# Token means and roots spread over the partitions by a product on TensorE in place of a DRAM round trip

**Profiler page.** How to read it: one execution, slowest core, us unless ns; L and a number is a source line. 1 busy time by engine, 2 the same in 40 slices (tenths; PEclk the granted TensorE clock), 3 DMA queues, 4 the chain that set the end, 5 groups by cost and what they waited for, 6 DMA issues and landing times.

```text
span 649.5 us, 7659 instructions; the slowest of 8 cores (586.9 to 649.5 us)
## 1 busy us (share of the span) xinstructions
PE 579.0 (89%) x2947; PEld 513.2 (79%) x2947; DVE 301.7 (46%) x656; ACT 222.7 (34%) x384; POOL 159.8 (25%) x85
## 2 busy tenths in 40 slices
PE   3889899989789779999999589869995999689998
PEld 2556565566679759999999489859995999689997
DVE  4879958354666443245352245235512444045411
ACT  0324334351441115665443243131432432232431
POOL 1131111014455302234544032133010331033000
PEclk9789979997999978888888678988885788768999
DMA  8995945459788753221205520221213030210201
GB/s 200 291 295 148 225 119 140 98 116 285 197 259 260 203 170 110 73 74 37 67 14 23 82 75 1 12 51 38 75 1 63 0 105 8 33 30 1 75 2 37
DMA packets 43218, 66.44 MB, mean 102 GB/s; under 512 B 10902, under 2 KB 38766, under 8 KB 42158
## 3 DMA queue, kind: packets, MB, share of 16 engines
q1 hardware_dynamic: 37103, 59.37, 35.0%
q0 software_dynamic: 1120, 4.82, 3.0%
q10 hardware_dynamic: 4959, 1.77, 2.2%
HBM read 46.62 MB, written 19.33 MB: 102 GB/s over the span
## 4 chain that ended last, share of the span: by engine, by line
PE 61%; DMA 20%; DVE 7%; POOL 4%; SPq 3%; ACT 3%; issue 3%; ACTq 0%; DVEq 0%; POOLq 0%
PE bank L580 10%; PE bank L581 10%; PE bank L582 10%; PE bank L606 9%; DMA r_scr<-rr 5%; DMA MB<-r_scr 5%; PE bank L773 4%; PE bank L775 4%; PE bank L774 4%; PE bank L793 3%; SPq L369 3%; DMA x_scr<-CX 2%; PE bank L885 2%; DMA q_scr<-AQ 2%; POOL G L521 2%
## 5 line engine op out<-in xcount | busy, mean ns | idle before, releaser
L606 PE MATMUL bank<-XS,DW 96*120 96x392 f32 x256 | 101.1, 540 | 3.6 <-ACT AQ L1026 2.9
L1198 ACT ACTIVATE S<-bank,b 128x392 f32<-128x392 f32 x48 | 28.1, 586 | 146.3 <-PE bank L582 112.6
L606 PEld LDWEIGHTS bank<-XS,DW 96*120 96x120 f32 x256 | 47.9, 198 | 36.6 <-issue 8.0
L1026 ACT ACTIVATE AQ<-bank,bias,scale 120x392 f32<-120x392 f32 x64 | 42.6, 677 | 86.7 <-PE bank L606 56.4
L580 PE MATMUL bank<-XRH,W1H 128*128 128x392 f32 x144 | 54.0, 375 | 13.7 <-DVE XRL L1561 10.1
L543 POOL TENSOR_TENSOR rk<-kn,nhalf 128x16 f32<-128x16 f32 (+3 forms) x16 | 43.4, 2726 | 66.6 <-DVE kn L1528 66.6
L773 PE MATMUL bank<-WKVH,XH 128*128 128x384 f32 (+1 forms) x150 | 55.8, 372 | 0.1
L580 PE MATMUL bank<-SH,W2H 128*128 128x392 f32 x144 | 55.2, 383 | 0.0
L775 PE MATMUL bank<-WKVH,XL 128*128 128x384 f32 (+1 forms) x150 | 54.8, 365 | 0.0
L774 PE MATMUL bank<-WKVL,XH 128*128 128x384 f32 (+1 forms) x150 | 54.8, 365 | 0.0
L581 PE MATMUL bank<-XRL,W1H 128*128 128x392 f32 x144 | 53.7, 373 | 0.0
(11 more groups left out here) (178 smaller groups left out, 1172.1 us busy)
## 6 DMA issues: line engine op xcount, KB each, us to landing
XS<-in_xs SPq DMA_DIRECT2D x7, 1218.0 KB, 8.3
q_scr<-AQ SPq DMA_DIRECT2D x32, 147.0 KB, 4.2
CQ<-q_scr SPq DMA_DIRECT2D x8, 588.0 KB, 7.6
CX<-in_xt SPq DMA_DIRECT2D x8, 588.0 KB, 5.3
x_scr<-CX SPq DMA_DIRECT2D x8, 588.0 KB, 6.5
X<-x_scr SPq DMA_DIRECT2D x7, 576.0 KB, 4.0
pair_scr<-VKO SPq DMA_DIRECT2D x32, 101.1 KB
V<-v_scr SPq DMA_DIRECT2D x4, 588.0 KB
```

The lines of the kernel that those rows point to most:

```text
L606: last = mm(bank[(2 * g + h) % 3][0:MO, 0:CT].rearrange("p (r w) -> p r w", w=WK), DW[:, 2 * g + dx, :], xs[:, h * HALF:(h + 1) * HALF, dx ...
L1026: fn(AQ[:, g % AQ_SLOTS, h * CT:(h + 1) * CT], bank[(2 * g + h) % 3][0:MO, 0:CT], ACT.Identity, bias=bias0[:, g:g + 1], scale=scale0[:, g: ...
L1198: fn(S[:, j % 2, :], bank[j % 2][:, 0:T], ACT.Silu, bias=b1[:, j:j + 1]).then_inc(s["s_s"], 1)
```

**Timings so far.**

| what | value |
|---|---|
| time, median of 3 runs (lowest, highest) | 644.76 us (644.69, 646.96) |
| the profiled execution: span of its slowest core, core 7 | 649.5 us |
| spans of cores 0 to 3 | 586.9, 599.1, 595.5, 606.8 us |
| spans of cores 4 to 7 | 643.4, 640.8, 647.8, 649.5 us |
| mean granted TensorE clock, median of cores 0 to 3 and of 4 to 7 | 0.946, 0.874 |
| core 7, busy: PE, DVE, ACT, POOL | 579.0, 301.7, 222.7, 159.8 us |
| core 7, PE busy between 335 and 575 us | 207.7 us of 240 |
| core 6, PE busy between 335 and 575 us | 218.0 us of 240 |
| chain of waits, core 7: PE; `r_scr<-rr`; `MB<-r_scr` | 61%; 5%; 5% of the span |

**Computes.**

```python
def _L1_conv_ref(x, qkv_w, proj_w, proj_b, ln_g, ln_b, fc1_w, fc1_b, fc2_w, fc2_b):
    xs = jnp.transpose(x, (0, 2, 3, 1)).reshape(B, L, Cc)
    mu = jnp.mean(xs, axis=-1, keepdims=True)
    var = jnp.mean((xs - mu) ** 2, axis=-1, keepdims=True)
    xn = (xs - mu) / jnp.sqrt(var + EPS) * ln_g + ln_b
    mid = jax.nn.silu(xn @ fc1_w + fc1_b) @ fc2_w + fc2_b
    qkv = (xs @ qkv_w) ...            # q, k, v by heads
    q = q / norm(q);  k = k / norm(k)
    attn = einsum('bhld,bhle->bhde', k, v)
    o = 0.5 * v + 1.0 / math.pi * einsum('bhld,bhde->bhle', q, attn)
    o = o / norm(o) + mid
    return o @ proj_w + proj_b

x = x + _L0_conv_ref(_gn(x), ...)
x = x + _L1_conv_ref(_gn(x), ...)
```

**Modification.** The mean is copied beside the root as before. GpSimd then multiplies the identity, 98 x 98, by each of the 8 columns of `rr`, which gives 8 diagonal blocks `DG` (98 x 2 x 4 x 98, f32; it lies where MH and ML lie). TensorE multiplies a 98 x 128 block of ones with the 392 columns of either half, into two PSUM banks, and ScalarE copies these to `RB` and `MB`. The DRAM buffer and the three transfers per tile are gone. In the tile loop the product stands ahead of `turn_o` at step 5; for the first tile it stands ahead of the first queries, and the order of `norm_affine(0)` and the third query copy is swapped.

```diff
-    r_d = scratch("r_scr", (2, SUB, TS))
+        ones = sb("ones", [P, P], at=list(top))
+        DG = sb("DG", [TS, 2, SUB, TS], at=list(at))
...
+            pool.memset(ones[:, :], 1.0).then_inc(s["ones_s"], 1)
+            pool.wait_ge(s["ident_ld"], 16)
...
             def token_rs(n):
                 pool.wait_ge(s["rve_s"], n + 1)
                 pool.tensor_tensor(rr[:, 0, :], rve[:, :], nhalf[0:TS, 0:SUB], ALU.pow).then_inc(s["rr_s"], 1)
+                pool.wait_ge(s["rr_s"], n + 1)
+                after(pool, "pj", n - 1)
+                pool.tensor_tensor(DG[:, :, :, :].rearrange("p a u t -> p (a u) t"),
+                                   ident[0:TS, 0:TS].unsqueeze(1).to_broadcast([TS, 2 * SUB, TS]),
+                                   rr[:, :, :].rearrange("p a u -> p (a u)").unsqueeze(2).to_broadcast([TS, 2 * SUB, TS]),
+                                   ALU.mult).then_inc(s["dg_s"], 1)
...
+            def spread_roots(n, banks):
+                pe.wait_ge(s["dg_s"], n + 1)
+                for i, p in enumerate(banks):
+                    mm(bank[p][:, 0:T], ones[0:TS, :], DG[:, i, :, :].rearrange("p u t -> p (u t)"),
+                       start=True, stop=True).then_inc(s["sp_mm"], 1)
...
                 for k in range(KC):
+                    if k > 0 and not last:
+                        pe.wait_ge(s["mr_s"], 2 * (n + 1) + k)
                     for u in range(SUB):
...
                 fc1(n, 0)
+                if first:
+                    pe.wait_ge(s["mr_s"], 2)
                 fc1(n, 1)
...
                     if i == 5 and not last:
+                        pe.wait_ge(s["q_ev"], (n + 1) * KC + 2)
+                        pe.wait_ge(s["qq"], (n + 1) * KC + 2)
+                        spread_roots(n + 1, (6, 7))
                         turn_o(n, last)
...
+            pe.wait_ge(s["ones_s"], 1)
+            key_bank_free(1)
+            spread_roots(0, (7, 1))
             query_first()
...
-            def roots_out(n):
-                act.wait_ge(s["rr_s"], n + 1)
-                act.dma_start(r_d.rearrange("a u p -> p a u"), rr[:, :, :], allow_slow_non_contiguous=True).then_inc(s["r_st"], 16)
-
-            def roots_spread(n):
-                act.wait_ge(s["r_st"], n * 16 + 16)
+            def take_roots(n, banks):
+                after(act, "xsr", n)
                 for i, rows in enumerate((RB, MB)):
-                    act.dma_start(rows[:, :], r_d[i:i + 1].rearrange("o u p -> o (u p)").to_broadcast([P, T])).then_inc(s["r_ld"], 16)
+                    act.wait_ge(s["sp_mm"], 2 * n + i + 1)
+                    fn(rows[:, :], bank[banks[i]][:, 0:T], ACT.Copy).then_inc(s["mr_s"], 1)
...
-                    if (t, u) == (KVT - 1, 2):
-                        roots_out(0)
                     values_out(t, u)
-                    if (t, u) == (KVT - 1, 3):
-                        roots_spread(0)
...
                 silu(n, 6)
                 if not last:
-                    roots_out(n + 1)
                     query_out(n + 1, 1)
                     query_out(n + 1, 2)
+                    take_roots(n + 1, (6, 7))
                     if first:
                         attended_h(n)
-                    roots_spread(n + 1)
                 silu(n, 7)
...
-            for o in range(KC):
-                query_out(0, o, (4, 2, 5))
+            take_roots(0, (7, 1))
+            query_out(0, 0, (4, 2, 5))
+            query_out(0, 1, (4, 2, 5))
             norm_affine(0)
+            query_out(0, 2, (4, 2, 5))
...
             def scale_x(n):
-                dve.wait_ge(s["r_ld"], n * 32 + 32)
+                dve.wait_ge(s["mr_s"], n * 2 + 2)
```

More of the change, by code:

```diff
@@ L265, in build @@
             kxs kxh kxl k_mm v_mm k_sq k_ev v_ev k_red k_rs k_hat v1_st0 v1_st1 at_mm ab_s
-            x_ld v_ld y_ld y_st xh xl xt_mm bn_s ag_s rve_s rr_s r_st r_ld xsm xsr xaf xrh xrl
+            x_ld v_ld y_ld y_st xh xl xt_mm bn_s ag_s rve_s rr_s ones_s dg_s sp_mm mr_s xsm xsr xaf xrh xrl
             q_mm q_ev qq qs_mm qn_s rq_s qa_mm o_sc o_mx o_sq o_red ro_s o_fin ot_mm
```

**Effect.** The edit saved 6.0% of the run time.

The kernel after takes 604.26 us (median of 4 runs, 600.65 to 614.04), before it took 645.86 us in the four runs timed beside it: 41.6 us less. The ratio is 0.940, 95% interval 0.925 to 0.955; it is taken from the fast runs alone, two of the four of the kernel after, so it isn't the quotient of the two medians.

What follows compares the result with a forecast made beforehand. TensorE was taken to set the end from 335 us on, with core 6 slowest after the change: about 20 + 6 - 6.8, near 19 to 20 us, plus 2 for timed runs; 644.8 - 22 gives 622 us, range 605 to 636.

Steps and rivals of the forecast that it cites:

- The five gaps: TensorE on core 7 from 335 us on: waits for the roots' round trip, 32.4 us together, which the change removes.
- Two f32 products a tile: Work added on TensorE, 392 columns each: 0.85 us apiece at a clock of 0.8, 6.8 us in four tiles.
- Diagonals on GpSimd: GpSimd's multiply over 98x784: about 2 us, with roots ready 11 us before the product's place, so nothing should wait.
- The slow clock behind the gaps: TensorE in tiles 1 and 2: clock 0.52 just after a gap, about 3 us each beside the wait, won back.
- strongest way to a loss: Gaps closed, the busy die's clock sinks from 0.80 to 0.72, eating 26 us: near 650 us; chance of slower 0.03.
- Core 6 would set the end: Core 6, span 647.8 us, idles only 22 us, gains near 19 to 20 us net and then bounds the kernel.

**Why the change gained 41.6 us where 22 were forecast.**

**Main cause.** TensorE sets the end, and before the change the norm of the next tile stood behind a store to DRAM, its completion and a broadcast load. With this round trip taken off TensorE's path the slowest core's tile stage fell from 299.5 to 238.2 us: 32.0 us of idle time and 29.3 us of work done at a lower clock. What the wait costs depends on how long the round trip takes on that core: with the transfers kept but issued by SyncE, the stage took 233.3 us on a core where store and load together took 12 to 14 us, and 269.7 and 269.9 us on two where they took 19 to 23 us, in the same execution. A kernel that waits for it is as slow as its worst core; with the product all eight cores need 238 to 240 us.

The 29.3 us have two parts. On those two slow cores the clock was full between the gaps, and TensorE was busy for 240 us against 230 us on the core that hardly waited: some 10 us are the half clock right behind the gaps. Before the change, with as many matmul records and 32.4 us of waits against 27, it was busy for 264 us: some 24 us more go with the 0.81 level. Both are estimates from these busy times; 10 + 24 less 5 for the new products gives the 29. The idle time and the 10 us are shown to come from the wait. That the 24 us do is not shown (see what stays open).

**The five gaps, 32.4 us on core 7, would all close.** They did: no wait of TensorE is left in the tiles, and 35.4 us of idle time in the slowest core's tile stage became 3.4 us. On core 6 the forecast left 2 us; none stayed. It named only a long store, 13.63 us; ahead of the first tile and in it the long part on core 7 was the load into MB, 14.95 and 15.44 us.

**Two f32 products a tile, 6.8 us in all.** Too dear: without products, diagonals and copies the stage took 233.4 us against 238.0, so they cost 4.6 us (5.5 us by busy time). The estimate was taken from convolution matmuls of the same width, 0.68 us each, and then stretched to a clock of 0.8 that the kernel after didn't have.

**Diagonals on GpSimd near 2 us, off the path.** They took 1.82 us on average and held nothing up.

**The slow clock behind the gaps, 6 us, charged to two of the five gaps; the 0.8 between them left as it was.** This is the term that failed. Four gaps of 33.1 us, made on all cores without any transfer, cost 47.4 us, so 3.6 us each beside the idle time. On core 0 of the kernel before, 8.0 us of gaps cost 16.7 us: its stage of 250.0 us fell to 233.3 us on a core with 0.6 us of gaps and without product. And on the slowest core the busy time fell by 29.3 us, about five times the 6 us, although 16 matmul records came on, because the stage's mean clock rose from 0.81 to 1.00. The forecast took the 0.8 between the gaps for a trait of the busy die that the change would leave alone; it even made a still lower clock its strongest way to a loss. The opposite held: TensorE, busy without a break on all eight cores for 238 us, was granted 1.00 in the profiled execution. The Trainium skill ("TensorE: Matmul & The Clock Gate", section "Seeing it yourself") describes a limiter that holds a die at 13/16 of the clock, 0.81, while its cores run dense matmuls. The level agrees with the 0.81 of the trace before; that dense work on all cores holds it down isn't what was measured here, and by that rule the 234.8 us of busy time would have been about 289 us, an estimate from 234.8 / 0.8125.

**Core 6 would set the end, so only about 20 us count.** Wrong as well: its stage fell from 294.4 to 238.1 us, as it had the same low clock. The slowest core now is whichever enters the tiles last. In the two profiled executions that entry came 16.5 us later than core 7's before, in code that the change leaves as it was, and although its key and value products took 96.3 us at a clock of 1.00 against 107.2 us at 0.82. Of 61.3 us this left 44.8 in the spans, 649.5 to 604.7. The forecast had no term for it: without this chance it would have missed by more.

**What the blocked ScalarE was worth.** With the store alone put back, and ScalarE made to wait for it, six cores kept 238 us and two went to 243 and 244 us; the time, 606.9 us, hardly moved. There the silus waited 3 us at most for the store, while on core 7 before the change two of them waited 22.0 us together, so blocking behind a long store wasn't measured by itself. And the blocking isn't the whole: with ScalarE free and the round trip on SyncE the kernel still took 631.8 us, with the kernel before at 654.2 us beside it. On an undisturbed core the net gain of the change is 12 us (250 to 238), 16.7 for the gaps less 4.6 for the product.

**What stays open.** First, why the round trip takes so much longer on some pairs of cores. The traces show what goes with it. In the kernel before, the two cores of a pair (0 and 1, 2 and 3, and so on) issued the store of the same tile 11.3 to 14.3 us apart on the pairs 0-1 and 2-3, each counted from the start of its own span, and all their round trips took 12.2 to 14.7 us. On 4-5 and 6-7 the stores were 0.6 to 5.1 us apart, and the round trips took 19.0 to 23.2 us. With the round trip on SyncE, the pair 0-1 was 22 to 25 us apart and took 12.1 to 14.2 us; the other three were 0.7 to 8.4 us apart and took 15.4 to 22.7 us. So the round trips of a pair seem to get in each other's way when they are issued close together; no kernel that shifts one core against the other was run.

Second, what brings the clock level of 0.81. It isn't bound to the waits: on cores 6 and 7 of the kernel before it stood from 250 to 345 us, ahead of the first store of roots. Of the kernel with the store alone put back, one run of four had a mean clock of 0.81 to 0.83 on cores 0 to 3, and of the kernel without any spread, whose tiles wait for no round trip, one of four had 0.83 to 0.87 there. It is more frequent with them: of 14 further runs of the kernel before, 12 had a core with a mean clock below 0.90, none of 4 runs of the kernel after (gaps lower this mean too: with the made gaps two cores of one run had 0.88). In the profiled executions gaps alone didn't bring the level, nor did store and loads that nobody waits long for, while a kernel with loads beside the product had it on two cores ahead of the tiles. A kernel with both product and a waited-for round trip wasn't tried, nor a store in fewer, longer pieces. So of the 29.3 us by which the slowest core's busy time fell, some 24 us are measured to be gone with the wait, and not shown to be gone because of it.

**What to carry to other kernels.**

A small reduction result that must reach all partitions is worth a product with ones on a loaded TensorE: 1.2 us a tile here, against a round trip through DRAM that took 12 to 15 us where the two cores of a pair kept apart and 15 to 23 us where they didn't. A gap of TensorE costs more than its length: 3.6 us more for gaps of 8 to 10 us, and 2.2 us more on average for gaps of 1 to 3 us, so price a wait with the clock behind it. Where cores do the same work at different speeds, read the wait on the slowest pair, compare when its two cores issue their transfers, and don't take its low clock as given.

**What the hardware showed unexpectedly.**

The same store, 784 elements of 4 bytes, took 6.3 to 8.4 us from issue to the dependent issue on cores 0 to 3 of the kernel before, and up to 13.95 us on cores 4 to 7, side by side. The load into MB took 4.1 to 7.5 us on the first four cores, and up to 15.8 us on the others. Core 7 before (chain of waits: start, length, what):

```profile
352.83 14.95 DMA MB<-r_scr
412.96 15.44 DMA MB<-r_scr
```

Of one tile's store and load on a slow core mostly one was long and the other near its usual length: on core 7 a store of 6.9 us stood ahead of the first of these loads. The slow cores were those whose partner issued its store within 5.1 us. The Trainium skill ("DMA: Bandwidth & Descriptors", section "Anatomy of one DMA — SWDGE (gpsimd) path") puts the fixed cost of a DMA from that path at about 2 us, most of it the wait for the write receipt, and says that it can be surprisingly long with HBM as the target. The stores here, from the queues of ScalarE and SyncE, took three times the figure and more; how much of that is completion and how much the 784 single elements isn't shown.

The granted clock had three levels here: half, 0.81 and full. The 0.81 level came and went on cores in pairs in the profiled executions (6 and 7 in the key and value stage of the kernel with the loads beside the product); in two other runs all of cores 0 to 3 had a mean clock of 0.81 to 0.87. And eight cores with TensorE at 98 to 99% busy for 238 to 240 us (on core 4, 234.84 of 238.20) were all granted the full clock in one execution, where a kernel with more idle time, before, had 0.81 on half of them.
